# Second cross attention of a two-layer decoder: score halves paired by group, another order of the frame and of the score banks

**Trace summary.** How to read it: one execution, slowest core, us unless ns; L and a number is a source line. 1 busy time by engine, 2 the same in 40 slices (tenths; PEclk the granted TensorE clock), 3 DMA queues, 4 the chain that set the end, 5 groups by cost and what they waited for, 6 DMA issues and landing times. The chain is left out here.

```text
span 3130.1 us, 76110 instructions
## 1 busy us (share of the span) xinstructions
PE 2768.7 (88%) x28144; PEld 2020.1 (65%) x28144; DVE 2245.4 (72%) x5782; ACT 1664.7 (53%) x3243; POOL 961.2 (31%) x1219
## 2 busy tenths in 40 slices
PE   7998999999999999667998799999997999973980
PEld 6886566666666665556886466666665777763970
DVE  5997567777777776557886577767763899984656
ACT  4776555555555655343554244444443788862540
POOL 0000344555555554450000100000000134546771
PEclk9999999999999999688999799999997999995995
DMA  7930444544544544361000333333330878866768
GB/s 180 295 107 6 142 132 151 164 134 150 168 139 144 167 146 125 101 206 56 0 0 7 67 72 73 71 66 72 73 62 22 236 229 236 246 176 206 220 193 255
DMA packets 364826, 414.22 MB, mean 132 GB/s; under 512 B 108016, under 2 KB 330512, under 8 KB 364368
## 3 DMA queue, kind: packets, MB, share of 16 engines
q1 hardware_dynamic: 218176, 220.63, 26.4%
q10 hardware_dynamic: 127216, 139.94, 15.2%
q0 software_dynamic: 19104, 49.22, 4.6%
HBM read 125.33 MB, written 252.45 MB: 121 GB/s over the span
## 5 line engine op out<-in xcount | busy, mean ns | idle before, releaser
L814 POOL TENSOR_TENSOR x_rstd<-x_var,g_minus_half 112x1 f32<-112x1 f32 x128 | 74.7, 583 | 708.0 <-DVE x_var L810 707.3
L2190 DVE TENSOR_REDUCE x_top<-x_scores 112x2 f32<-112x750 f32 x256 | 228.2, 933 | 73.4 <-PE x_scores L2034 72.5
L1369 ACT ACTIVATE x_probs<-x_held,x_minus_top 112x488 f32<-112x488 f32 x256 | 177.7, 697 | 173.1 <-DVE x_minus_top L1425 173.1
L1242 POOL TENSOR_TENSOR x_probs<-x_probs,x_inverse 112x488 f32<-112x488 f32 x256 | 250.5, 999 | 10.2
L1283 PE MATMUL x_ring<-w_xkv,x_kv 128*122 128x512 f32 x512 | 236.3, 594 | 0.0
L1276 PE MATMUL x_ring<-x_kv,w_xkv 128*128 128x488 f32 x512 | 232.4, 587 | 1.1 <-ACT x_kv L1345 1.1
L932 ACT ACTIVATE x_v<-x_ring 122x512 f32<-122x512 f32 (+1 forms) x224 | 113.1, 505 | 181.9 <-PE x_ring L1283 151.8
L2137 ACT ACTIVATE x_probsT<-x_scores 125x1792 f32<-125x1792 f32 x96 | 159.8, 1665 | 83.6 <-PE x_scores L2052 83.6
L1419 DVE SCALAR_TENSOR_TENSOR x_held<-x_scores,x_keep 112x976 f32<-112x976 f32 x128 | 150.3, 1175 | 72.9 <-PE x_scores L1296 51.2
L814 POOL TENSOR_TENSOR a_rstd<-a_var,g_minus_half 112x1 f32<-112x1 f32 x64 | 35.6, 557 | 524.7 <-DVE a_var L810 524.7
L1237 POOL TENSOR_TENSOR x_inverse<-x_sums,x_minus_one 112x2 f32<-112x2 f32 x128 | 89.7, 701 | 226.4 <-ACT x_probs L1369 226.4
(11 more groups left out here) (471 smaller groups left out, 7361.3 us busy)
## 6 DMA issues: line engine op xcount, KB each, us to landing
expert_slots<-d_empty ACTq DMA_DIRECT2D x32, 3612.0 KB, 16.8
by_position<-r_by_position SPq DMA_DIRECT2D x64, 784.0 KB
first_slots<-d_empty SPq DMA_DIRECT2D x8, 3612.0 KB, 32.0
r_bias<-by_position SPq DMA_DIRECT2D x64, 392.0 KB
m_rows<-expert_slots SPq DMA_DIRECT2D x143, 129.0 KB
x_kq_swapped<-x_kq_raw ACTq DMA_DIRECT2D x64, 243.5 KB, 3.6
x_slots<-x_kq SPq DMA_DIRECT2D x512, 30.4 KB
m_rows<-expert_replies SPq DMA_DIRECT2D x32, 448.0 KB, 8.6
```

The costliest lines, as they stand in the source:

```text
L1242: self.nc.gpsimd.tensor_tensor(probs, probs, self.inverse[0:T, u:u + 1].to_broadcast([T, XK]), ALU.mult).then_inc(self.weighted, 1)
L1369: nc.scalar.activation(self.probs[u % 6][0:T, :], self.held[m % 2][0:T, i, :], ACT.Exp, scale=self.scale, bias=self.minus_top[0:T, m % 2, ...
L2190: nc.vector.tensor_reduce(self.top[0:T, g, 2 * half:2 * half + 2], self.scores[0:T, at:at + 1024].rearrange("t (a c) -> t a c", c=512)[:, ...
```

**Timings so far.**

| | before |
|---|---|
| median of 3 runs | 3132.9 us (3130.69 to 3140.84) |
| the profiled execution, its own time | 3131.92 us |
| span of the profile | 3130.1 us |
| TensorE matmul busy | 2768.7 us, 88% |
| VectorE busy | 2245.4 us, 72% |
| ScalarE busy | 1664.7 us, 53% |
| GpSimd busy | 961.2 us, 31% |
| scores of the second cross attention, first and last start | 1738.8 to 2376.5 us |

**Task.**

```python
def _L1_xattn_ref(query, key, value, Wq, Wk, Wv, Wo, bo):
    ...
    q = split_heads(query @ Wq.T)
    k = split_heads(key @ Wk.T)
    v = split_heads(value @ Wv.T)
    q = _apply_rope(q)
    k = _apply_rope(k)
    scale = 1.0 / jnp.sqrt(jnp.asarray(HD, dtype=q.dtype))
    logits = jnp.einsum('bhqd,bhkd->bhqk', q, k) * scale
    attn = jax.nn.softmax(logits, axis=-1)
    out = jnp.einsum('bhqk,bhkd->bhqd', attn, v)
    out = out.transpose(0, 2, 1, 3).reshape(b, t, d)
    return out @ Wo.T + bo
...
x = x + _L1_xattn_ref(_layernorm(x, axis=-1), ctx_1024, ctx_1024, L1_xattn_Wq, ...)
```

**Patch.** Two lists change, and nothing else: the order of the frame's steps and the pair of banks of each score step. No step's age changes. In the old order the spells of half groups are `h0 g0`, `g1`, `h1 g2` and `h2 g3 h3`; in the new one `h0 g0`, `h1 g1`, `h2 g2` and `h3 g3`. `tr1` moves behind `k1` and `back1`.

```diff
-        self.plan = Flow(2, [("h0", 3), ("g0", 3), ("headsB", 5), ("tr0", 4), ("g1", 3), ("q", 1), ("back0", 5),
-                             ("tr1", 4), ("k1", 1), ("k0", 1), ("stats", 0), ("scale", 0), ("back1", 5), ("h1", 3),
+        self.plan = Flow(2, [("h0", 3), ("g0", 3), ("headsB", 5), ("tr0", 4), ("q", 1), ("back0", 5), ("h1", 3), ("g1", 3),
+                             ("k1", 1), ("back1", 5), ("tr1", 4), ("k0", 1), ("stats", 0), ("scale", 0), ("h2", 3),
                              ("g2", 3), ("onT", 5), ("rope", 1), ("v0", 2), ("ctx0", 0), ("tr2", 4), ("v1", 2),
-                             ("xT", 0), ("h2", 3), ("g3", 3), ("h3", 3), ("ctx1", 0), ("headsA", 4), ("v2", 2),
+                             ("xT", 0), ("h3", 3), ("g3", 3), ("ctx1", 0), ("headsA", 4), ("v2", 2),
                              ("project", 5), ("put", 3)],
...
-        self.first_pair = {"g0": 0, "g1": 0, "g2": 2, "g3": 1, "h0": 1, "h1": 0, "h2": 2, "h3": 0,
-                           "tr0": 1, "tr1": 0, "tr2": 0}
+        self.first_pair = {"h0": 0, "g0": 2, "tr0": 0, "h1": 2, "g1": 0, "tr1": 1, "h2": 0, "g2": 2, "tr2": 0,
+                           "h3": 2, "g3": 1}
```

**After the run.** The edit cost 0.6% of the run time.

The kernel after took 3157.02 us (median of 5 runs, 3154.03 to 3161.5) against 3138.12 us of the kernel before (median of 5 runs, 3130.69 to 3142.07). The ratio is 1.006, with a 95% interval of 1.0044 to 1.0077: slower by about 19 us. The profiled execution after took 3157.02 us for a span of 3155.2 us, the one before 3131.92 us for 3130.1 us, so the two traces differ by 25.1 us.

The account below looks back on a forecast made before the run. The prediction took TensorE's order and waits in the second cross attention as the bound. +1.4 us for each of 32 batches (+43 us), less about 3 us for fewer maxima, gave +40 us: 3173 us, range 3150 to 3190.

Parts of the forecast that it names:

- TensorE bounds the stage, so only its order and its waits count.: In the second cross attention TensorE was busy 197.30 of 200 us, so only its order and waits were counted.
- `tr0` to `tr1` (2.98 us) was exactly filled before, and `g1` would now start where `tr1` did.: Between the first two transposed score steps, g1, q and back0 just filled 2.98 us; g1 would now wait, its pair not overlapping.
- From `tr0` to `onT` +1.4 us.: In each frame's stretch up to onT, counted from 1968.80, 4.84 us would become 6.2 us: +1.4 us a batch.
- Two maxima instead of three behind the rotation give back about 0.1 us a batch, 3 us in all.: At the frame's end VectorE has one maximum fewer behind the rotation, taking back perhaps 0.1 us a batch, 3 us.
- Times 32 batches.: The +1.4 us was taken for each of 32 batches of the second cross attention, giving +43 us.
- The other side: if the exponentials finished in time, 0.7 us a frame saved.: If ScalarE's exponentials finish early enough, all four pairs run together, saving 32 times 0.7 us: 3111 us; chance of faster 0.12.

**Why the prediction was right, and where its size was off.**

The prediction said slower, 3173 us in a range of 3150 to 3190. Measured were 3157 us, a ratio to the kernel before of 1.006 (1.0044 to 1.0077): the direction and the main cause hold, the size was too large by a factor of two, +40 us where +19 came.

Some names first: `g` and `h` steps are the two halves of a group of heads, whose scores serve for the row maxima; `tr` steps make the scores again, transposed; a frame is one turn of the pipeline, one batch's worth of work. `put` places the maxima into the queries; `q`, `k0`, `k1`, `back0`, `back1`, `onT`, `v0` and `ctx0` are TensorE's other steps between, which share a ring of two banks. The exchange is a DMA, issued by ScalarE, that swaps rows of the queries and keys for their rotation on VectorE.

**The main cause of the slowdown.** `g1`, `g2` and `g3` write score banks that the `tr` step just ahead used, and those are free only when ScalarE has taken the exponential of all four banks (1.66 us, in one instruction). TensorE issues in order, so it starts `h1`, waits, and starts `g1` 0.56 us later, and the pair takes 1.45 us where the pair `h0 g0`, which waits for no exponential, takes 0.90. `h2 g2` takes 1.28 and `h3 g3` 1.49 us. From step to step the half groups take 4.84 us of a regular frame instead of 3.83, which is 1.0 of the 1.17 us by which it grew. With each exponential of the new order cut in two, so that the needed banks come free half way, all four pairs took 0.90 us, the frame fell from 20.59 to 19.67 us and the kernel from a ratio of 1.006 to 0.9977 of the old one. The same cut in the old order left its regular frame at 19.41 us and its time at a ratio of 0.9987 (0.9974 to 1.0). That shows the cause by taking it away, with a control. By the count of banks another choice of pairs would not help: there are three, a `tr` step takes two, so while its exponential runs only one of two half groups finds a free pair. That halves in different rows of the array do run together is seen in x8 taking 0.90 us where x4 takes 0.80. The Trainium skill says in "TensorE: Matmul & The Clock Gate", Part 3, The mechanism, that matmuls start and end in strict program order and that weight loads overlap running matmuls only where the row groups differ; by that rule the wait of `g1` stops all that comes behind it, and the trace agrees: `onT`, whose input and ring bank were free at 1980.64 us, began at 1983.74, behind `g2`, which had to wait until 1982.86 for the exponential.

**Point by point.**

- *TensorE bounds the stage, so only its order and its waits count.* Right for regular frames: 197.3 of 200 us busy before, 199.7 after. In eight of the old order's 27 full frames it waited 0.39 to 2.12 us for others, six times for VectorE at `put` and twice for ScalarE at `ctx0`, and this the forecast left out.
- *`tr0` to `tr1` (2.98 us) was exactly filled before, and `g1` would now start where `tr1` did.* Right: `g1` started 2.92 us behind `tr0`, and `g2` 2.92 us behind `tr1`.
- *From `tr0` to `onT` +1.4 us.* Right: 7.82 became 9.16 us, +1.34. The parting of `k1` from `k0` has a share of 0.2 us in it: with `back1` they took 2.94 us before and 1.68 + 1.46 us after.
- *Two maxima instead of three behind the rotation give back about 0.1 us a batch, 3 us in all.* This term was mis-sized, and it acts in another way. From `onT` to the next `h0` the regular frame did become 0.17 us shorter (9.48 to 9.31 us), but only 0.05 of it at `put`, 0.10 ahead of `ctx0` and the rest at the half groups. What the maxima cost lay in the long frames: six of the 27 took 20.18 to 20.51 us before, since the exchange of queries and keys came late and `put` waited for VectorE. With one maximum of the old kernel shortened by about 0.75 us the exchange was late as often, yet these frames were gone, the mean of the 27 fell from 19.69 to 19.47 us, which is 6 us in all, and the kernel took 0.9979 of its time (0.9963 to 0.9995), 6.6 us less. With a third maximum put back into the new order the mean grew from 20.56 to 20.73 us, a quarter of it in one frame that VectorE did not cause; the ratio of 1.0102 (1.0075 to 1.0129) overlaps that of the kernel without it, so for the new order this is not shown.
- *Times 32 batches.* This step failed most. It took the growth of a regular frame, 1.25 us with the term before taken off, for all 32: +40 us, where the stage grew by 20.9 us. Only 27 intervals ran as full frames, and there the mean went from 19.69 to 20.56 us, +0.87, which is +23.5 us instead of +34; 8 of these 10 us are missing because the old order's mean was 0.3 us above its regular frame. For the remaining five the forecast had +6 us; the first interval fell from 23.87 to 21.43 us, the long one in the middle and the last two together hardly changed (-0.2 and +0.01 us).
- *The other side: if the exponentials finished in time, 0.7 us a frame saved.* They did not finish in time. The 0.7 us were too much as well: the old order's half groups ran in four rows, not five spells, of 0.90, 0.80, 0.90 and 1.52 us, 4.12 in all, and four pairs of 0.90 would take 3.60, 0.5 us less. Even when the exponentials were cut in two and all four pairs ran together the gain over the old regular frame did not come: 19.67 against 19.41 us. ScalarE was then 1.12 us busy issuing the exchange just when the copy behind `onT` was wanted, and `ctx0` waited 0.49 us for that copy (read from the trace; no run moved the exchange). The cut kernel's small lead over the old one (7 us) does not come from its full frames, whose mean is 19.69 us in both, but from the first interval (21.00 against 23.87 us) and the last two (31.32 against 36.90 us together), less 1.9 us lost in the long interval in the middle.

**What stays open.** Why the exchange lands 0.7 to 1.2 us late in some frames of the old order and in few of the new one was not tried, nor why ScalarE needs up to 2.25 us instead of 1.12 to issue it in a few frames. Of the 2.4 us by which the first interval is shorter about 1 is a shorter wait of `put` (0.54 instead of 1.50 us); the rest is not explained. The traces differ by 4.2 us outside the stage (25.1 less 20.9), which no run explains; the median difference of 19 us has an interval of 14 to 24 us, and single executions of one kernel spread over 10 us and more.

**What to carry to other kernels.**

Two pieces of work that could share the array do so only if both may start at once, so before pairing them look at who last held the bank of the second one; where one long reading instruction holds several banks, cutting it in the order in which they are wanted can free the first half way. In a software pipeline take the mean of many frames from the trace, with the long ones and both ends, before multiplying by the number of batches: a regular frame told +1.2 us here, the mean +0.87. Slack at the end of a chain behind a DMA is worth something even where the regular frame doesn't show it.

**What the hardware showed that was not expected.**

- A pair of half groups whose second half starts 0.56 us late takes 1.45 us against 0.90 us, and all of it counts as busy: TensorE was busy for 199.7 of 200 us in the slower kernel and for 197.3 in the faster one, which ran 4% more matmuls in that time.
- The exchange, issued by ScalarE in two DMAs, kept its queue for 1.12 us in most frames and for up to 2.25 us in a few: with 1.12 us a copy whose input was complete at 1951.38 us started at 1952.25 us.
- Cutting an exponential over 125 x 1792 elements in two cost ScalarE only 0.07 us (1.73 against 1.66 us).
